# A two-layer graph kernel on one core: zero products at the start, and a new order of its steps on all engines

## The diff under test

At the start, VectorE fills half a block of d_rows with zeros and TensorE multiplies it by itself twice into ps_u, which is overwritten later. The weights and biases are issued before the adjacency. `scores(0, 0)` stands ahead of `project(0, 1)`. Batches 0 and 1 have one written list together, and so have 6 and 7; batches 2 to 5 take a new common list. The steps after the gathers (`gather`, `second_product`, `y_out`, `add_out`, `stats_f`, `scale_f`, `norm_f`, `store`) take a range of row blocks in place of a half, and the second half of batch 7 is done as rows 4 to 5 and rows 6 to 7, with 256-column gathers. In batch 7 the moves write into a_rows and `norm_x` into a part of h_sum, in place of aT and x1p.

```diff
-        yT = sb("yT", [P, 2, HALF])
+        yT = sb("yT", [P, N])
...
+        def y_bank(b, i0, i1):
+            c = (i1 - i0) * P
+            if b == B - 1 and i0 >= HB:
+                c0 = (i0 - HB) * 2 * P
+                return ps_u[:, c0:c0 + c]
+            return ps_y[:, 0:c]
...
+        def turned(b):
+            t = a_rows[:, :, :].rearrange("p i (q j c) -> p i q j c", q=NQ, c=Q)
+            return t if b == B - 1 else aT[:, :, :, :, :]
+
+        def gathered(b):
+            return h_sum[:, (b - 1) % 2, :, 0:H] if b == B - 1 else x1p[:, :, :]
...
             def move_blocks(b, half):
                 sp.wait_ge(a_turned, NB * b + HB * (half + 1))
-                wait(sp, y_done, 2 * (b - 1) + half + 1)
+                if b == B - 1:
+                    sp.wait_ge(d_ready, NB * b + HB * (half + 1))
+                    sp.wait_ge(deg_done, NB * b + HB * (half + 1))
+                else:
+                    wait(sp, y_done, NB * (b - 1) + HB * (half + 1))
...
+            def first_products():
+                pe.wait_ge(warm_in, 1)
+                for c in (slice(0, HALF), slice(HALF, N)):
+                    pe.matmul(ps_u[:, c], d_rows[:, 0, 0:P], d_rows[:, 0, 0:HALF], start=True, stop=True)
...
+                gather(b, 0, HB, 0, 2)
+                gather(b, HB, NB - 2, 0, 1)
+                gather(b, NB - 2, NB, 0, 4)
+                gather(b, 0, HB, 2, 3)
...
+                second_product(b, HB, NB - 2)
+                gather(b, NB - 2, NB, 7, 8)
+                second_product(b, NB - 2, NB)
...
+                if b == B - 1:
+                    act.wait_ge(ctx_done, NB * b)
+                else:
+                    wait(act, y_done, NB * b)
+                normalize(gathered(b), c_rows, "x", i0, i1).then_inc(x1p_ready, i1 - i0)
...
+            def zeros():
+                dve.memset(d_rows[:, 0, 0:HALF], 0.0).then_inc(warm_in, 1)
```

In the middle batches SyncE's new list has the store ahead of the move, where the old one had it behind:

```diff
             def batch(b, p):
...
+                next_a(b, 0)
+                next_x(b)
+                next_a(b, 1)
+                next_a(b, 2)
+                next_a(b, 3)
+                store(p, 0, HB)
+                move_blocks(b, 0)
```

More of the change, by code:

```diff
@@ L537, in last_batch @@
[L537 to L570 removed]
+                context_near(b, 2)
@@ L644, in first_batch @@
                 x_high(b, 0)
+                diagonal(p, 1)
+                d_out(p, 2)
+                exps(p, 5)
+                d_out(p, 3)
                 x_high(b, 1)
-                weights()
-                exps(b, 0)
+                exps(p, 6)
+                diagonal(p, 2)
+                d_out(p, 4)
+                diagonal(p, 3)
+                exps(p, 7)
+                degree(p, 3)
+                diagonal(p, 4)
+                d_out(p, 5)
+                degree(p, 4)
@@ L981, in _ @@
-            first_batch(0)
-            for b in range(1, B):
+                add_out(p, 0, HB)
+                row_max(b, 7)
+                masked(b, 6)
+                stats_f(p, 0, HB)
+                masked(b, 7)
+                turn_blocks(b, 6)
+                turn_blocks(b, 7)
+                add_self(b, HB, NB - 2)
+                row_sums(b, 1)
+                stats_c(b, HB, NB - 2)
+                stats_x(b, 0, HB)
+                affine(b, HB, NB - 2)
+                add_out(p, HB, NB)
@@ L983, in _ @@
+                norm_f(b, HB, NB - 2)
+                norm_f(b, NB - 2, NB)
+            zeros()
+            first_batches(1, 0)
+            for b in range(2, B - 1):
                 batch(b, b - 1)
-            last_batch(B - 1)
+            last_batches(B - 1, B - 2)
         @block.gpsimd
```

1099 lines of the change are left out of this document (717 added, 382 removed).

## The program it belongs to

```python
u = x @ x.T / 128 ** 0.5
delta = softmax(u) * adj
att = delta / (delta.sum(-1) + 1e-10)
ctx = upper(att) @ (x @ Wl.T + bl) + diag(att) @ (x @ Ws.T + bs) + lower(att) @ (x @ Wr.T + br)
x1 = layernorm(x + relu(ln_w * norm(ctx) + ln_b))
d = (adj.sum(-1) + 1e-5) ** -0.5
out = layernorm(x1 + (d[:, None] * adj * d[None, :]) @ (x1 @ W1) + b1)
```

## Where the time went without the edit

| what | value |
|---|---|
| median of 3 runs | 470.94 us (470.53 to 471.64) |
| the profiled execution | 471.01 us, its span 469.3 us |
| TensorE busy | 449.1 us, 96% of the span |
| VectorE / ScalarE / GpSimd busy | 377.3 / 297.9 / 301.7 us |
| DMA | 76.72 MB, mean 163 GB/s |

### One profiled run, no edit

The page is one execution under the profiler, slowest core; times in us unless marked ns, Lnnn a source line. Parts: engine busy times, 40 slices in busy tenths (PEclk is TensorE's granted clock), DMA queues, the critical chain, the costliest instruction groups (busy, mean ns, idle before and its releaser), DMA issues. The chain is left out here.

```text
span 469.3 us, 8696 instructions
## 1 busy us (share of the span) xinstructions
PE 449.1 (96%) x2691; PEld 362.1 (77%) x2691; DVE 377.3 (80%) x675; ACT 297.9 (63%) x610; POOL 301.7 (64%) x362
## 2 busy tenths in 40 slices
PE   3999999999999999999999999999999999999792
PEld 2889986798858988599876997679885898769641
DVE  2798889878996889968898688977889688988625
ACT  2477786477673686657855676737776478567620
POOL 2024666765858559486685767676684966959862
PEclk9999999999999999999999999999999999999897
DMA  6359318991299605994089902997059940883701
GB/s 220 115 195 243 91 30 233 257 329 52 64 232 255 258 1 127 263 254 164 3 185 272 341 10 58 255 218 279 1 118 261 247 184 1 183 228 85 180 0 45
DMA packets 64253, 76.72 MB, mean 163 GB/s; under 512 B 5680, under 2 KB 55984, under 8 KB 64208
## 3 DMA queue, kind: packets, MB, share of 16 engines
q1 hardware_dynamic: 64144, 76.11, 58.8%
q0 software_dynamic: 64, 0.07, 0.0%
HBM read 38.40 MB, written 4.19 MB: 91 GB/s over the span
## 5 line engine op out<-in xcount | busy, mean ns | idle before, releaser
L418 PE MATMUL ps_y<-aT,x1p 128*128 128x512 f32 x240 | 113.5, 600 | 3.0 <-issue 2.5
L1013 POOL TENSOR_TENSOR dM<-dT,parts 128x384 f32<-128x384 f32 x64 | 65.8, 1028 | 73.4 <-ACT dT L604 73.0
L399 PE MATMUL ps_c<-h_sum,dT 128*128 128x128 f32 x896 | 110.5, 275 | 0.0
L399 PEld LDWEIGHTS ps_c<-h_sum,dT 128*128 128x128 f32 x896 | 106.7, 192 | 4.0 <-issue 3.3
L597 ACT ACTIVATE e_rows<-ps_u,nmax 128x1024 f32<-128x1024 f32 x62 | 68.9, 1111 | 58.5 <-DVE nmax L769 58.3
L777 DVE CUSTOM_DVE_ANT_0 d_rows<-e_rows,a_rows 128x1024 f32<-128x1024 f32 x64 | 79.9, 1256 | 10.1 <-PE ps_d L384 8.9
L769 DVE TENSOR_REDUCE nmax<-ps_u 128x1 f32<-128x1024 f32 x62 | 75.3, 1215 | 13.2 <-PE ps_u L332 13.2
L604 ACT ACTIVATE dT<-ps_d 128x1024 f32<-128x1024 f32 x64 | 65.4, 1022 | 27.7 <-PE ps_d L384 27.4
L784 DVE STREAM_TRANSPOSE a_blk<-a_rows 128x1024 f32<-128x1024 f32 x64 | 77.5, 1229 | 0.3 <-DMA a_rows<-in_adj_dram 0.3
L418 PEld LDWEIGHTS ps_y<-aT,x1p 128*128 128x128 f32 x240 | 43.9, 192 | 38.9 <-issue 36.8
L384 PE MATMUL ps_d<-parts,d_rows 128*128 128x128 f32 x512 | 66.6, 273 | 1.7 <-DVE dsum L777 1.7
(11 more groups left out here) (86 smaller groups left out, 691.9 us busy)
## 6 DMA issues: line engine op xcount, KB each, us to landing
a_rows<-in_adj_dram SPq DMA_DIRECT2D x64, 512.0 KB, 6.1
aT<-a_blk SPq DMA_DIRECT2D x256, 128.0 KB, 2.6
x_rows<-in_x_dram SPq DMA_DIRECT2D x8, 512.0 KB, 3.9
out_dram<-fin SPq DMA_DIRECT2D x16, 256.0 KB, 5.7
wraw<-in_L_gnn_Wl_dram SPq DMA_DIRECT2D x1, 64.0 KB, 4.3
w_sb<-in_L_gnn_weight_dram POOLq DMA_DIRECT2D x2, 32.0 KB, 4.2
wraw<-in_L_gnn_Wr_dram SPq DMA_DIRECT2D x1, 64.0 KB, 4.1
wraw<-in_L_gnn_Ws_dram SPq DMA_DIRECT2D x1, 64.0 KB, 4.2
```

The source lines that it names most:

```text
L399: pe.matmul(ps_c[:, c_place(b, i), :], dT[:, i % 2, j, :], h_sum[:, b % 2, j, k * H:(k + 1) * H], start=t == 0, stop=False)
L418: last = pe.matmul(y_bank(b, half), x1p[:, j, :], aT[:, blocks_of(half), :, j, :].rearrange("p i q c -> p (i q) c"), start=j == 0, stop=j ...
L1013: pool.tensor_tensor(dM[:, i % 2, :, :], dT[:, i % 2, i, :].rearrange("p (a c) -> p a c", a=1).to_broadcast([P, 3, P]), parts[:, :, :], AL ...
```

## On the chip

Change in run time: -1.3%.

| | before | after |
|---|---|---|
| runs, us | 470.53 to 471.69 (4) | 463.69 to 466.18 (4) |
| median, us | 471.29 | 465.14 |
| ratio, 95% interval | | 0.9869 [0.9835, 0.9903] |
| profiled execution, us | 471.01 | 465.88 |
| its span, us | 469.3 | 464.2 |

The changed kernel is 1.3% faster. The forecast was 462.6 with a range of 458.5 to 467: the time is inside the range, but the forecast is 2.5 us too low. By the profiled spans the gain is 5.1 us, where 8.4 were forecast; the next sections look for the missing 3.3.

What follows compares the result with a forecast made beforehand. TensorE, busy 449.1 of 469.3 us, bounds the kernel, so only the two ends can give. 469.3 - 5.8 - 1.0 - 1.6 = 460.9, with 1.7 outside the span 462.6 us; range 458.5 to 467.

Steps and rivals of the forecast that it cites:

- start: Up to the first context product, at 23.3 in place of 28.67: 5.8 us gained, bounds 3.4 and 6.5.
- middle: Five middle batches in another order with fewer gather pieces: zero, with a us and a half either way.
- before the last context product: Last two batches: gathers of batch 6 spread between products remove TensorE's waits; 1.0 us gained, bounds 0.5 and 1.1.
- from there to the end: Last context product to the end: 26.8 us for 28.4, 1.6 gained; bounds 5.0 gained, 1 lost.
- zero products: At the start, before x lands: run from about 1.2 to 4.6 us, bringing TensorE's full clock to the first scores.
- rival B: At the start, gaps undo the warming and the clock stays low until near 13: 2.4 us lost, 465.0; chance 0.15.
- load order ... waits for nothing: At the start: weights land at 6.4; biases and second x go ahead of later adjacency rows, delaying no masked multiply.
- Rival C: VectorE cannot keep up in batches 0 and 1; 4 us of the earlier start waited away: 466.6; chance 0.14.
- Rival D: Middle batches: the first half's move, behind the store, lands late past 3.5 us slack; 475, slower; chance 0.06.
- S + 9.5: Last batch: ScalarE's last degree sums end 9.5 us after the last scores; only then may the second half move.
- the 20.0: Behind the last context product: 15.7 us work, 2.6 move wait, 0.8 clock, 0.9 yT waits; it was 20.8.
- Rival A: At the end, the move is no obstacle: no wait, no fallen clock, 3.4 us less, 459.2; chance 0.20.

Runs made afterwards that it cites:

- m_plain_bias: c_half0_first with the three bias loads reading 128 different rows of 512 bytes instead of one row 128 times (wrong biases): 461.61 us, ratio 0.9795.
- j_again: The changed kernel itself, unaltered, run once more on the chip of the third set: 465.54 us, ratio 0.9881.
- k_half0_no_zero: The changed kernel with the four half-0 gather steps first and the zero products and their memset taken out: 462.32 us, ratio 0.9814.
- a_no_zero: The changed kernel without the zero products and their memset: 464.97 us, ratio 0.9871.
- b_zero_alone: The kernel before, with only the zero products and their memset added in front: 470.58 us, ratio 0.9990.
- g_scores_late: The changed kernel with the second projection ahead of the first scores again, on TensorE and VectorE: 469.18 us, ratio 0.9960.
- e_half_move: The changed kernel with only eight of the sixteen transfers in the last batch's second half move (part of the output wrong): 462.29 us, ratio 0.9815.
- c_half0_first: The changed kernel with the last batch's four half-0 gather steps put ahead of the first gather of the second half: 462.75 us, ratio 0.9832.
- l_half0_x_later: c_half0_first with the second x issued behind the second adjacency block and the LayerNorm constants behind the fourth: 464.18 us, ratio 0.9843.
- f_old_homes: The changed kernel with the last batch's moved adjacency and x1p back in the old buffers, with the old waits: 470.75 us, ratio 0.9989.
- h_halves: The changed kernel with the last batch's second half processed and stored as one half, not two pairs: 467.38 us, ratio 0.9921.

## Looking back

### Why the prediction was right, and where it was not

The sum by the profile, span against span (a minus is a gain):

| term | forecast | profile |
|---|---|---|
| start | -5.8 | -4.9 |
| middle | 0 | +0.5 |
| before the last context product | -1.0 | -0.9 |
| from there to the end | -1.6 | +0.2 |
| span | 460.9 | 464.2 |

The start is 28.67 - 24.19 and the 0.4 for the turn_x drawn forward, as in the prediction. The terms miss by 0.9, 0.5, 0.1 and 1.8 us, all to the slow side. None cancels another; it is the width of the range, 4.4 us upward, that holds them. And of what was to give the 5.8, the zero products (2.4 by rival B) are not borne out by the medians: that the sum still came this near is in part luck.

- **Start, mis-sized by 0.9.** The first context product came at 24.19, not 23.3. The step that failed is "load order ... waits for nothing": it looked at adjacency and weights, not at the biases, which landed at 10.2. In before they were never waited for (there the first bias addition, at 10.64, waited for its product and the row maximum at 15.17 for slow scores), so no row priced them. Only 0.3 of the 0.9 lies before the first row maximum (10.67 for 10.4). The other 0.6 lies behind it: 13.5 us to the first context product, where 12.9 were forecast. The second projection waited for the late bias addition, and the second maximum waited 0.66 us for its scores. With the biases in time (m_plain_bias) the first maximum comes no sooner (10.73), but the second at 12.65 in place of 13.01, and the first context product at 23.82. So the biases are 0.4 of the 0.9; the last 0.2 behind the first maximum is the size of the forecast's own chain (whose pieces, 10.4, 11.5, 0.9 and 0.4, add up to 23.2 and not 23.3).
- **Zero products.** They ran as foreseen (1.51 to 5.09, a memset of 0.48 within 0.3 to 0.7), and the clock was up for the first scores. But the prediction saw in them a condition of the 5.8 (rival B: 2.4 us less without the clock). Removing them cost nothing in the median, twice (0.9871 for 0.9869 and 0.9881; 0.9814 for 0.9832), and adding them to before gained nothing. The intervals rule out 2.4 us; they do not rule out a gain of under one. The trace row was right, and its weight in the sum was wrong, for three reasons that the profiles show: the clock can fall again before the scores (j_again), fast scores may only wait for a late bias addition (k_half0_no_zero), and what remains is met at the other end (a_no_zero). With the biases in time the row maximum does wait for TensorE (m_plain_bias); that kernel without zero products was not run, so there they may be worth something.
- **Rival B** as written ("the gaps undo the warming") did not occur in the first profile after. It occurred in j_again, the same kernel, behind waits of 1.36 and 0.83 us (granted clock 0.50 from 10 to 12 us), and in b_zero_alone and g_scores_late, where a 1.9 and a 3.0 us wait brought the slow passes back. So B is part of this kernel, but its price is not 2.4 us: a_no_zero runs with the slow passes in the same time.
- **Middle, +0.5 in a range of 1.5.** The time from the second batch's turn_x to the last one's (91.55 to 368.40 in after, 93.36 to 369.76 before) is 276.85 for 276.40 us. This small sum hides two things. Before, four of the five batches take 55.0 to 55.2 us and one takes 56.06, with a wait of 0.49 on the moved adjacency (at 136.30) that the new order does not have; all of the new ones take 55.2 or more. And two of the new five take 0.36 us longer than the other three (55.58 for 55.22). In these VectorE starts the bias addition of a block 0.36 us later than the products it waits for end, its next masked multiply is late by that, and a transpose waits (the three waits on dsum, 1.2 us in all). The two long batches stand in all ten profiles of the new order with the zero memset at the head of VectorE's program, and in neither without it (a, k). Why is open; no run was made for it.
- **Rival C** (VectorE cannot keep up) did not occur: VectorE was 9.54 of 10 us busy in 20 to 30, TensorE 10.00 of 10. **Rival D** neither: the moves of the first half were issued from 372.77 on, directly behind the store (372.28) as foreseen, and landed at about 386.4, 6 us before the gather at 392.4; the slack was worked out as 3.5.
- **Before the last context product**: it started 5.3 us earlier than before (435.03 for 440.33), which is 4.9, less 0.5 and 0.9 more. The term comes out as forecast, but only as what is left over: it holds all that batches 0, 1, 6 and 7 gained or lost besides. The piece that the prediction added up itself, from the end of the last scores on, took 18.4 us for 18.7 (417.04 to the last context product's end by its passes, 435.48).
- **End, 1.8 short.** The wait on a_moved, 2.6 forecast, was 2.85, at the place foreseen, the first 256-column gather; e_half_move shows that the move is its cause. What held back the move is less clear: the last degree sum ended at 426.74, 0.2 us behind the S + 9.5 of the prediction, but SyncE was busy with the sixteen transfers of the first half until 426.82. The clock took 1.6 in place of 0.8 in this run; in j_again it took 0.1, so half of the full price was a fair mean and wrong for either run. The rest: 1.4 for the two short yT waits with the pipeline's gaps around them (by the starts of the products and 0.215 for each 256-column pass; forecast 0.9), 0.24 before the first gather, some 0.5 in the gap around the wait and at the last product's end; the tail gave back 0.5 (6.3 for 6.8). The 18.7 and the 6.8 were right within half a us; the 20.0 between them was 22.4, and 0.8 of that is the clock.
- **Rival A** (459.2) did not occur: the wait was real. c_half0_first and e_half_move gained 2.4 and 2.9 us by taking it away, where A had 3.4.
- **The Trainium skill** (TensorE: Matmul & The Clock Gate, Part 1) was cited for a clock that rises at moments that differ between runs. The runs show such a difference for the fall. The two profiles of the changed kernel differ at both ends, and before and b_zero_alone, which have the same list behind the last context product, both stand 2.53 us there: before then has a granted clock of 0.50, b_zero_alone one of 1.00 from 445 to 446:

```profile
445.36 1.96 PE L419 MATMUL ps_y<-aT,x1p 128*128 128x512 f32 x4 [2.53 <-issue]
```

(Four passes are 1.96 us there and 3.39 in the earlier trace rows.) On the smaller last transfer, the Trainium skill's section (DMA: Bandwidth & Descriptors, Anatomy of one DMA) gives its fit for transfers that GpSimd issues, and this one is SyncE's, which the prediction does not say; the trace agrees with the fit roughly even so: from the end of the last scaling (461.84) to the end of the span 2.4 us, against 2.8 for twice the bytes, 0.4 where the fit gave 0.3.

What the parts are worth by the medians, each taken out of the changed kernel: spare homes 5.6 us, scores ahead 4, pairs 2, zero products nothing that shows; each within about 2 us. They add up to more than the 6.1 gained. Such values need not add up: a loss at one end can be met at the other, as in a_no_zero and j_again, and without the spare homes the old wait takes the gain of the rest.

### What to carry to other kernels

Before you price a start, list every load that the first consumer needs and where each lands, small ones too: the 64 KB biases, not x or the weights, held up VectorE's start here, and the zero products that made TensorE faster bought nothing that shows. If a wait on a transfer is left at the end, move work that does not need it ahead (2.4 us here) rather than fill it. Take a part out alone before you credit it: the part that looked best in the trace was worth nothing measurable in time, and taking out the one with one sentence in the prediction lost nearly all of the gain.

### What the runs showed of the hardware

- Loads that read one 512-byte row 128 times were slow: 34 to 65 GB/s by stretch from 5 to 8 us with DMA engines up to 98% busy in the changed kernel, where in m_plain_bias, with 128 different rows in the same place, it was 152 to 312 GB/s. Those landed 3.0 us after issue, the others 3.5 to 8.0.
- TensorE's passes were slow again behind waits of 1.86 (b_zero_alone), 1.92 (l_half0_x_later), 2.53 (before), 2.85 (after), 3.01 (g_scores_late) and 6.48 us (f_old_homes), and not behind waits of 2.09 (g_scores_late, at the end), 2.33 (j_again), 2.41 (h_halves), 2.53 (b_zero_alone, at the end) and 2.60 (a_no_zero). In j_again they were slow at the start, too, behind waits of 1.36 and 0.83 a short stretch of passes apart. So the length of the wait alone does not decide: from 1.86 to 2.85 us both come, and 2.53 did each. Behind 0.54 to 0.73 us, in the four profiles with the half-0 gathers first, they were not slow.
- VectorE's and GpSimd's work side by side can double a duration. The same addition of 128x512 took 0.70 us beside GpSimd's scaling and 1.43 beside its multiplication to dM:

```profile
105.24 0.70 DVE L1102 SCALAR_TENSOR_TENSOR c_rows<-c_rows,x_rows 128x512 f32<-128x512 f32 x1 [0.99 <-POOL c_rows L233]
...
159.96 1.00 POOL L1373 TENSOR_TENSOR dM<-dT,parts 128x384 f32<-128x384 f32 x1
160.09 1.43 DVE L1102 SCALAR_TENSOR_TENSOR c_rows<-c_rows,x_rows 128x512 f32<-128x512 f32 x1 [0.62 <-POOL c_rows L233]
```

The Trainium skill (GPSIMD Engine Reference, Specifications) says that the two engines share their way to SBUF and contend where a VectorE instruction has two inputs there; both additions have two. In the first case it was GpSimd that was slowed: its scaling of 128x128 that started at 105.19 took 0.99 us, where four of them together take 1.74 elsewhere (445.52). So both rows agree with it, and which engine pays differs from row to row.

In the new order the addition meets the multiplication in every middle batch, and the masked multiply, 1.22 us as a rule, takes 1.93 beside it once a batch; VectorE's busy time rose from 377.3 to 385.9 us for three instructions more. No run separated what this costs; a common middle batch got longer by 0.2 us (55.22 for 55.04).
